# Message of the preceding pair ahead of the low half of this pair on DVE, in the third stage of a four-stage graph network

### Which function is being tuned?

```python
ei = jnp.concatenate([x[src], edge_attr], axis=-1)
core = jnp.maximum(ei @ W1 + b1, 0.0) @ W2 + b2
gate = jax.nn.sigmoid(ei @ Wg + bg)
msg = gate * core
agg = jax.ops.segment_sum(msg, dst, num_segments=x.shape[0])
out = agg + x
mu = jnp.mean(out, axis=-1, keepdims=True)
var = jnp.var(out, axis=-1, keepdims=True)
out = (out - mu) * jax.lax.rsqrt(var + EPS) * gamma + beta
# behind it, outside: x = layernorm(x + out)
```

### What was edited?

In the steps of the third stage DVE makes the message of pair `p - 1` ahead of the low half of pair `p`; before, it made the low half first. No operation, buffer, wait or signal is added or taken away.

```diff
                     gate_sum(c, p)
-                    hidden_low(c, p)
                     if not first or p >= 1:
                         message(c, p - 1)
+                    hidden_low(c, p)
```

### What does the profiler show before the change?

The page is one execution under the profiler, slowest core; times in us unless marked ns, Lnnn a source line. Parts: engine busy times, 40 slices in busy tenths (PEclk is TensorE's granted clock), DMA queues, the critical chain, the costliest instruction groups (busy, mean ns, idle before and its releaser), DMA issues.

```text
span 7727.6 us, 126813 instructions
## 1 busy us (share of the span) xinstructions
PE 5415.4 (70%) x22602; PEld 3743.3 (48%) x22602; DVE 4394.5 (57%) x11913; ACT 1767.5 (23%) x3253; POOL 5029.3 (65%) x5181
## 2 busy tenths in 40 slices
PE   6999466666000466667999999999876767666665
PEld 3444234344000234334988888888644444344443
DVE  7700366665000365665777777777656666566666
ACT  3545111111000000001433333333211211133332
POOL 0477777777777777776444444444477777677775
PEclk9999687787555788887999999999866767676766
DMA  6454344444100344445555455555433333444444
GB/s 175 143 159 149 78 113 113 113 112 105 6 3 3 87 118 119 118 119 116 143 134 133 131 133 133 133 133 133 106 109 112 112 111 112 94 117 118 118 118 96
DMA packets 806729, 865.04 MB, mean 112 GB/s; under 512 B 582365, under 2 KB 627251, under 8 KB 794021
## 3 DMA queue, kind: packets, MB, share of 16 engines
q0 software_dynamic: 251904, 656.71, 31.7%
q1 hardware_dynamic: 498374, 60.19, 5.4%
q10 hardware_dynamic: 56412, 147.72, 5.1%
HBM read 713.27 MB, written 148.72 MB: 112 GB/s over the span
## 4 chain that ended last, share of the span: by engine, by line
PE 35%; issue 17%; POOL 15%; DMA 14%; DVE 9%; DVEq 6%; SPq 2%; POOLq 0%; ACT 0%; ACTq 0%
PE ps L1357 16%; POOL r_src L426 11%; PE ps L1439 6%; DVEq L755 4%; DMA arena<-t_h,rec 3%; PE ps L1450 3%; POOL arena L450 3%; DVE acc L788 3%; DMA arena<-t_rel,rec 3%; DMA rec<-r_dst 2%; DMA arena<-t_x,rec 2%; DMA arena<-t_y,rec 2%; DVE onehot L781 2%; PE ps L1416 2%; PE ps L1375 1%
## 5 line engine op out<-in xcount | busy, mean ns | idle before, releaser
L1357 PE MATMUL ps<-arena,onehot 128*128 128x256 f32 (+1 forms) x4992 | 2000.0, 527 | 1637.1 <-DMA arena<-t_h,rec 739.7
L1357 PEld LDWEIGHTS ps<-arena,onehot 128*128 128x128 f32 x4992 | 1103.6, 250 | 2461.7 <-issue 1593.2
L788 DVE TENSOR_TENSOR acc<-acc,ps 128x256 f32 (+1 forms) x3328 | 1400.1, 421 | 1213.2 <-PE ps L1357 1156.5
L450 POOL DMA_INDIRECT arena<-t_pg,rec x832 | 815.3, 980 | 1016.7 <-DMA rec<-r_dst 413.6
L426 POOL DMA_INDIRECT r_src<-scat x800 | 951.6, 1190 | 517.8 <-issue 509.6
L781 DVE TENSOR_SCALAR onehot<-lane,rec 128x128 f32<-128x128 f32 x2496 | 745.5, 311 | 898.7 <-DMA rec<-r_src 615.6
L450 POOL DMA_INDIRECT arena<-t_y,rec x832 | 796.4, 957 | 292.2 <-issue 194.8
L450 POOL DMA_INDIRECT arena<-t_rel,rec x832 | 793.7, 954 | 282.9 <-issue 214.7
L450 POOL DMA_INDIRECT arena<-t_h,rec x832 | 791.9, 952 | 266.3 <-issue 216.3
L450 POOL DMA_INDIRECT arena<-t_x,rec x832 | 794.2, 955 | 262.7 <-issue 161.8
L1357 PE MATMUL ps<-arena,early 128*128 128x256 f32 x1664 | 647.5, 519 | 452.8 <-DMA arena<-t_rel,rec 237.2
(11 more groups left out here) (184 smaller groups left out, 8338.7 us busy)
## 6 DMA issues: line engine op xcount, KB each, us to landing
t_rel<-arena ACTq DMA_DIRECT2D x98, 1024.0 KB, 4.1
rec<-r_dst SPq DMA_DIRECT2D x1664, 3.0 KB
early<-in_edge_attr SPq DMA_DIRECT2D x832, 32.0 KB
arena<-t_rel,rec POOLq DMA_INDIRECT x832
arena<-t_h,rec POOLq DMA_INDIRECT x832
arena<-t_pg,rec POOLq DMA_INDIRECT x832
arena<-t_x,rec POOLq DMA_INDIRECT x832
arena<-t_y,rec POOLq DMA_INDIRECT x832
```

The costliest lines, as they stand in the source:

```text
L450: pool.indirect_dma_start(out=G[:, s, 0:width], out_offset=None, in_=table, in_offset=bass.IndirectOffsetOnAxis(ap=r[:, column:column + 1] ...
L788: V.tensor_tensor(a, a, bank[:, 0:width], ALU.add).then_inc(done[L], 1)
L1357: T_.matmul(ps[j % 4][:, 0:width], rows_of, G[:, j % U, 0:width], start=True, stop=True).then_inc(summed[L], 1)
```

### What were the times without the change?

| | |
|---|---|
| time, median of 3 runs | 7733.22 us (7726.76 to 7734.43) |
| profiled execution | 7729.34 us, span 7727.6 us |
| busy in the whole span: TensorE, DVE, ScalarE, GpSimd | 70%, 57%, 23%, 65% |
| busy in 4600 to 4900 us, in the third stage: TensorE, DVE, ScalarE, GpSimd | 280.98, 223.66, 112.25, 139.18 of 300 us |
| granted TensorE clock, whole span; 4600 to 4900 us | 0.801; 0.96 |
| low half, L983, in 4600 to 5400 us | 173 times, mean 679 ns |
| message, L1001, there | 174 times, mean 682 ns, 7.1 us idle before it |

### Faster or slower?

Run time went up by 0.67%.

The changed kernel takes 7783.95 us (7781.48 to 7785.6, four runs), the kernel before 7733.34 us (7726.76 to 7734.43, four runs). The ratio is 1.0067, 95% interval 1.0050 to 1.0084: 51 us slower, clear of the noise. The forecast was 7766 us, a rise of 33 us, with a range up to 7784 us; the measured median lies on its edge, and the ratio applied to 7733.22 us gives 7785 us, just beyond it.

A forecast was written before the change was run, and what follows sets the result against it. The third stage was taken as TensorE-bound except at one wait per turn, on a cycle through DVE, record reload and GpSimd. 0.7 us a turn in 47 turns gave 33 us, so 7766 us, range 7752 to 7784.

The forecast's parts named there:

- one slot of 0.60 us a turn: Where each turn ends, message 6 ahead of low half 7 makes TensorE's bias matmul restart 0.60 us later.
- The other steps have slack: In all other steps the low half comes about 0.7 to 1.1 us later, still ahead of its matmuls, costing nothing.
- The upstream term: Step ahead of the record reload: DVE waits about 0.1 us for core matmuls, delaying the adds that release the records.
- The clock: A longer gap may keep TensorE's clock low for longer; no size given, left to the range's upper end.
- The rival outcome: Record reload and GpSimd's chain limit the turn; slack swallows the 0.60 us, near 7738 us; within 0.2%: chance 0.12.

### Why was the prediction right on the place and short on the size?

**Main cause: one more DVE operation on a serial cycle, in one step out of eight.** In the last step of a turn DVE comes out of a wait of some 4.5 us for a reciprocal root that GpSimd makes behind the landing of the next records and two gathers. TensorE stands by then and waits for the low half of pair 7. The change puts the message of pair 6 ahead of it, although that message has been ready for long and nobody waits for it. With the swap in this step alone the kernel took 41.8 us more than the kernel before on the same chip; with it in the other seven steps alone, 13.4 us more; with the root made earlier, so that there is no wait in this step, the swap cost 4 us, inside the noise. The whole change cost 51 us (ratio 1.0067, 1.0050 to 1.0084). The prediction had said this: slower, for this reason, by one slot of 0.60 us a turn. From the start of GpSimd's root to the bias matmul that TensorE restarts with it was 2.40 us before and 2.99 us after, within 0.01 us in every turn, and the same 2.99 us with the swap in this step alone: 0.59 us of DVE's slot, 28 us in 47 turns. The rest of the 51 us are the two terms below, the upstream one and the clock.

**The other steps have slack: right.** The prediction said that elsewhere the low half would be later, but still ahead of its reader. The smallest typical distance from its end to the bias matmul that waits for it shrank from 1.26 to 0.48 us (pair 6, median), and only pair 7 ever made TensorE wait. The delay itself was larger than the 0.7 to 1.1 us that the prediction gave: the distance of pair 1 shrank from 2.40 to 0.70 us, that of pair 3 from 2.00 to 0.70 us, 1.7 and 1.3 us less. With the early root, turns of 32.96 us came out in both orders.

**The upstream term: right in kind, wrong in place and size.** The prediction gave 0.1 us a turn to message 4 waiting for its core in the step ahead of the record reload. In that step DVE is so far behind that the message has no wait. It is message 2 in step 3 that stands (0.57 us in the mean), and DVE hands on 0.17 us of that as a backlog; GpSimd's root comes 0.24 us later in the median. With the slot of 0.6 us this makes the 0.85 us by which TensorE's wait grew, 40 us in 47 turns where the prediction had 33 us. That the step orders ahead of the last one cost something is shown by the 13.4 us of the kernel with those swaps alone; the way from message 2 to the root is read from the times in the trace, and no run isolates it.

**The clock was left out of the sum: this is the step that failed.** The sum was 0.7 us a turn, 33 us, and the clock was left to the upper end of the range. The measured turn grew by 1.27 us in the traces: 0.85 us of wait and 0.42 us, a third, of matmuls at the lower of TensorE's two clock levels. The granted clock of a turn was 1.00, 0.95 or 0.92, and its matmuls then took 33.3, 34.8 or 36.1 us, nothing between for most turns. With a mean gap of 2.39 us 9 of the 46 turns behind a gap kept the full clock, with 3.24 us none, and 9 turns had the low level for longer, against 3 before. The trace of the kernel before showed that something was there: the core matmuls behind the gap start 0.21 us apart (4800.98 to 4801.10 is still 0.12 us; those at 4801.31, 4801.52 and 4801.74 are 0.21 us apart), elsewhere 0.12 us. Unread matmuls in the gap kept the clock at 1.00 in both orders. They took 55.1 us off the kernel before, and the swap then cost 38.5 us, the wait alone (0.80 us a turn in those traces). The clock's part of the swap is thus 12 us by the times, which their noise doesn't bound well, and 20 us by the granted clocks in the traces. Of the 18 us that the forecast of 33 us lacks against the measured 51 us, the upstream term makes some 7 us and the clock the rest.

The Trainium skill, TensorE: Matmul & The Clock Gate, "Wait — 56ns, not 53.3ns?", gives a start-to-start time of the columns over 1.2 GHz at the low level and the columns over 2.4 GHz plus 2.5 ns at the full one; for 256 columns that makes, as an estimate, 213 and 109 ns. The trace agrees on the low level (0.21 us) and has 0.12 us at the full one, and the measured distance counts here. By these two measured distances a low stretch costs nearly half of its own length. The same page of the Trainium skill, "HAM oscillation — how this bites in real kernels", tells of a kernel in which every tile's wait for data throttles TensorE anew, and says that the cost of the transition is then paid with each tile instead of once. This kernel's turns show such a repeated fall: 37 of the 46 turns behind a gap had a granted clock under 1.00 before the change, and all 46 after.

The rows of the kernel before where the spacing changes (start us, us, engine, line, operation):

```profile
4800.98 0.32 PE L1439 MATMUL ps<-w2h,HTh 128*128 128x256 f32 x1
4801.10 0.41 PE L1439 MATMUL ps<-w2l,HTh 128*128 128x256 f32 x1
4801.31 0.41 PE L1439 MATMUL ps<-w2h,HTl 128*128 128x256 f32 x1
```

**The rival outcome did not happen.** The prediction's way to 7738 us was that slack behind the restart swallows the 0.60 us. TensorE runs without a gap from its restart to the step that begins the next reload, and nothing there can give time back.

**What stays open.** Why the root comes 0.24 us later when the adds that release the records come 0.17 us later was not isolated. Which gaps are followed by the low clock is open too: before, the turns that kept the full clock had gaps of 2.06 to 2.36 us ahead of them, and the low clock came behind gaps from 1.82 us on. In the traces the third stage grew by 61.8 us and the launch by 53.1 us. The stages ahead of it took 3644 us in the trace of before and 3635 us in that of after. They hold the same instructions, and among the traces of the experiments one has 3645 us and five have 3634 to 3637 us, for either order. So this is no effect of the change; what sets it wasn't looked for.

### What carries over to other kernels?

Where an engine comes out of a wait that other engines share, order its next operations by who is standing: first what the idle bottleneck reads, then what is merely ready. One operation of 0.6 us in the wrong place there cost 42 us over 47 turns, while the same swap in seven places with slack cost 13 us. Read the cost of a TensorE gap as the gap plus the low-clock stretch behind it, and look whether the clock in the turn's window is already below 1.00; and if a gap exists at all, look first for what stands in front of it: making one small root two gathers earlier removed the gap, 183 us, and with it any effect of the order.

### What did the runs show of the hardware?

The time lost to the low clock came in steps. In the kernel before, TensorE stood for 1.8 to 2.6 us once in about 37 us of dense matmuls in most turns, and in 37 of 46 the clock fell behind it. 1.5 us were lost each time, and in the kernel after nine turns lost more, most of them nearly twice that (34.8 and 36.1 us against 33.3 us). Turns with nearly equal gaps differed: those of 37.12 and 35.89 us above followed one another, behind gaps of 2.21 and 2.25 us, the first at 0.95 and the second at 1.00.

The moment differed as well. In the turn of the kernel before that restarts at 4800.28 the first core matmuls are 0.12 us apart, and the spacing turns to 0.21 us behind 4801.10. In the turn of the kernel after that restarts at 4866.26, behind 3.22 us, it is 0.21 us from the first ones on (4866.85, 4867.07, 4867.28).

Adding 14 matmuls a turn that nobody reads made the kernel 55 us faster, since they filled most of the gap (0.65 us a turn were left of 2.39 us): 35.6 us a turn instead of 36.9 us, at a granted clock of 1.00.
